# Mixture-of-experts stage after windowed attention: 36 full blocks ahead of the seam blocks instead of 20

**Profiler page.** The page is one execution under the profiler, slowest core; times in us unless marked ns, Lnnn a source line. Parts: engine busy times, 40 slices in busy tenths (PEclk is TensorE's granted clock), DMA queues, the critical chain, the costliest instruction groups (busy, mean ns, idle before and its releaser), DMA issues.

```text
span 443.9 us, 15734 instructions
## 1 busy us (share of the span) xinstructions
PE 382.7 (86%) x5561; PEld 245.6 (55%) x5561; DVE 351.0 (79%) x1271; ACT 308.5 (70%) x674; POOL 278.8 (63%) x364
## 2 busy tenths in 40 slices
PE   8898977999999979979989888978855989998881
PEld 8345443444545535544444444434745979998871
DVE  4678989987798898898898989798752667887761
ACT  2566685798888778778878756561852679888870
POOL 4233447585755798788887866755777600277776
PEclk9999998999999999999999969989886999999998
DMA  9915800000000000000000000102545322233310
GB/s 215 245 47 187 213 1 1 0 1 2 2 0 4 7 21 20 13 21 20 20 20 21 14 26 25 38 25 72 153 134 124 88 50 66 73 89 87 84 43 25
DMA packets 38437, 25.48 MB, mean 57 GB/s; under 512 B 13270, under 2 KB 35800, under 8 KB 38104
## 3 DMA queue, kind: packets, MB, share of 16 engines
q1 hardware_dynamic: 33384, 17.57, 16.4%
q0 software_dynamic: 4096, 6.43, 4.5%
q10 hardware_dynamic: 880, 0.48, 0.7%
HBM read 14.11 MB, written 10.21 MB: 55 GB/s over the span
## 4 chain that ended last, share of the span: by engine, by line
PE 45%; DVE 18%; issue 13%; ACT 9%; POOL 7%; SPq 6%; DVEq 1%; DMA 1%; ACTq 0%; POOLq 0%
PE bank L1769 7%; PE bank L1575 7%; PE bank L1750 6%; PE bank L1496 5%; SPq L509 3%; DVE mx L1228 3%; PE bank L1604 3%; PE bank L1617 3%; PE bank L1593 2%; DVE sm L1236 2%; ACT pt L844 2%; POOL rows_hbm L669 2%; POOL pn L693 2%; DVE gs L1043 2%; PE bank L1578 2%
## 5 line engine op out<-in xcount | busy, mean ns | idle before, releaser
L693 POOL TENSOR_TENSOR pn<-pe_,rs 128x512 f32<-128x512 f32 x64 | 67.4, 1052 | 70.0 <-DVE rs L1239 69.8
L1575 PE MATMUL bank<-aa,bd 64*64 64x256 f32 x512 | 71.2, 395 | 11.9 <-ACT pt L844 8.3
L669 POOL DMA_INDIRECT rows_hbm<-rowb,posu x64 | 64.9, 1014 | 22.2 <-issue 15.7
L710 POOL DMA_INDIRECT out<-bt,oidx x44 | 44.2, 1004 | 45.0 <-DVE bt L1373 34.4
L1578 PE MATMUL bank<-pt,bt 64*64 64x256 f32 x512 | 71.2, 396 | 0.0
L932 ACT ACTIVATE aa<-bank 128x512 f32<-128x512 f32 x91 | 55.0, 604 | 20.4 <-PE bank L1750 19.3
L856 ACT ACTIVATE pe_<-sc 128x512 f32<-128x512 f32 x64 | 40.6, 634 | 40.1 <-DVE sc L1231 33.0
L1228 DVE TENSOR_REDUCE mx<-bank 128x8 f32<-128x512 f32 x64 | 43.9, 685 | 21.6 <-PE bank L1575 21.3
L1575 PEld LDWEIGHTS bank<-aa,bd 64*64 64x64 f32 x512 | 33.8, 134 | 45.7 <-issue 32.7
L816 ACT COPY zs<-bank 128x512 f32<-128x512 f32 x64 | 37.1, 580 | 13.3 <-PE bank L1578 13.2
L1231 DVE TENSOR_TENSOR sc<-bank,mx 128x512 f32<-128x512 f32 x64 | 44.3, 692 | 2.2
(11 more groups left out here) (292 smaller groups left out, 959.8 us busy)
## 6 DMA issues: line engine op xcount, KB each, us to landing
zs<-rows_hbm SPq DMA_DIRECT2D x91, 66.0 KB
wloc<-in_L_conv_w_local SPq DMA_DIRECT2D x2, 1152.0 KB, 8.9
rows_hbm<-zrow SPq DMA_DIRECT2D x1, 1848.0 KB, 15.5
rows_hbm<-zrow SPq DMA_DIRECT2D x28, 66.0 KB
x_sb<-in_x SPq DMA_DIRECT2D x3, 512.0 KB, 10.9
wloc<-in_w SPq DMA_DIRECT2D x1, 1024.0 KB, 5.2
wloc<-in_w_last SPq DMA_DIRECT2D x1, 1024.0 KB, 8.0
rows_hbm<-rowb,posu POOLq DMA_INDIRECT x64, 2.3
```

Source lines behind the costliest of these rows:

```text
L669: nc.gpsimd.indirect_dma_start(out=rows_hbm, out_offset=bass.IndirectOffsetOnAxis(ap=posu[:, t:t + 1], axis=0), in_=rowb[:, t], in_offset= ...
L693: nc.gpsimd.tensor_tensor(pn[:, v % 2, :].rearrange("p (h j) -> p h j", h=HEADS), pe_[:, v % 2], rs[:, v % 2].unsqueeze(2).broadcast_to([P ...
L1575: scored = nc.tensor.matmul(dots[v % 2][same, w * 2 * P:(w + 1) * 2 * P], xq[same, t % 2, 2 * v + w], aa[same, t % 2, :, j0:j0 + WT], star ...
```

**Starting point.**

| | before |
|---|---|
| median of 3 runs | 446.91 us (446.05 to 448.9) |
| the profiled execution's own time | 445.73 us |
| its span in the profile | 443.9 us |
| TensorE (PE) busy | 382.7 us, 86% |
| VectorE (DVE) busy | 351.0 us, 79% |
| ScalarE (ACT) busy | 308.5 us, 70% |
| GpSimd (POOL) busy | 278.8 us, 63% |
| row loads of the expert stage | 91 of 66 KB |
| zero stores behind the classes | 28 of 66 KB |

**Task.**

```python
x = x + conv_block(ln(x))         # q, k, v = x @ w; softmax(q k') v per 8x8 window; + conv3x3(v); @ w_out
t = tokens(x)                     # 8192 x 64
xf = ln(t)
top_w, top_i = top_k(xf @ Wg + bg, 2);  top_w = softmax(top_w)
for e in range(8):
    h = gelu(xf @ W1[e] + b1[e])  # 64 -> 256
    out += w_dense[:, e:e+1] * (h @ W2[e] + b2[e])
t = t + out
```

**Modification.**

- 16 more full blocks go ahead of the seams: 36 full, 27 seam and 28 merged blocks. There are three tables instead of two. The new one (`third_table`, for blocks 20 to 35) is made between the sums of blocks 0 to 8 and read at block 9; the old second one (seams and merged blocks) is made between the sums of blocks 10 to 25 and read at block 35.
- Of the zero stores 8 go out after the load of block 13, and the other 20 one after each load from block 14 on; all 28 went out after the load of block 13.
- The reciprocal roots of tiles 16 to 63 are powers on GpSimd in pieces of 8 tiles, refined on VectorE, instead of square roots on ScalarE and reciprocals on VectorE. W1's folding moves one group later on GpSimd and ScalarE, and two groups later on VectorE; the gate weights are made one operation a step in group 4 instead of in one chain in group 3.
- The wait for the last rows sent moves from the first seam block to block 20, the same load; the weights of merged blocks are taken at 3 a 5 blocks instead of 18 a 25.

```diff
 EARLY = 5
 FIRST = TG * (BATCH[EARLY][0] + BATCH[EARLY][1]) - CLS
-REST = DYN - FIRST
+SECOND = NT - CLS
+REST = DYN - SECOND
 HEAD = 7
-TABLE = FIRST + 5
+TABLES = (None, 9, SECOND - 1)
 SEAMS = CLS - 1
-MERGED = FIRST + SEAMS
+MERGED = SECOND + SEAMS
...
         def taken_by(j):
 
-            if j <= TABLE:
-                return min(j + 1 + HEAD, FIRST)
+            if j < SECOND:
+                return min(j + 1 + HEAD, SECOND)
             if j < MERGED:
-                return FIRST + min(RING - 1, (j - TABLE + 1) * 7 // 10)
-            return min(DYN, FIRST + RING - 1 + (j - MERGED + 1) * 18 // 25)
+                return SECOND + min(RING - 1, (j - SECOND + 1) * 7 // 10)
+            return min(DYN, SECOND + RING - 1 + (j - MERGED + 1) * 3 // 5)
...
-                d, k = full_of(j), j - FIRST
+                d, k = full_of(j), j - SECOND
                 if j == 0:
                     sp.wait_ge(table_ready, 1)
                     sp.wait_ge(sent[0], 16 * (FIRST + CLS))
                 if k == 0:
                     sp.wait_ge(seam_at, 1)
                     sp.wait_ge(tails_zero, 16 * CLS)
+                if d == FIRST:
                     sp.wait_ge(sent[1], 16 * (NT - FIRST - CLS))
-                if d == FIRST:
                     sp.wait_ge(table_ready, 2)
+                if d == SECOND:
+                    sp.wait_ge(table_ready, 3)
                 if d is None and k % GANG == 0:
                     starts = values_of(sp, seamu[0:1, k + 1:min(k + 1 + GANG, CLS)], CLS * SEG)
-                if d is not None and (d - FIRST * (d >= FIRST)) % GANG == 0:
-                    starts = values_of(sp, tbu[0:1, d:min(d + GANG, FIRST if d < FIRST else DYN)], CLS * SEG)
+                if d is not None and d % GANG == 0:
+                    starts = values_of(sp, tbu[0:1, d:d + GANG], CLS * SEG)
                 wait(sp, xt3_done, j - (FAR if j < FIRST else REACH) + 1)
                 if j >= SLOTS:
                     i = j - SLOTS
                     sp.wait_ge(comb_ready, i + 1)
-                    if i < FIRST:
+                    if i < SECOND:
                         sp.wait_ge(stored[i % LANES], 16 * (i // LANES + 1))
-                start = starts[(d if d is not None and d < FIRST else k if d is None else d - FIRST) % GANG]
+                start = starts[(k if d is None else d) % GANG]
                 sp.dma_start(xr[:, j % SLOTS], rows_hbm[bass.ds(start, P), :]).then_inc(row_in[j % SLOTS], 16)
                 if j == FAR - 1:
-                    zero_tails(range(CLS))
+                    zero_tails(range(8))
+                if FAR <= j < FAR + CLS - 8:
+                    zero_tails([j - FAR + 8])
...
+            def first_powers(g, u):
+
+                k = 4 * g + u - 8
+                if k < 0 or QT + k * BT >= NT:
+                    return
+                cols_k = slice(QT + k * BT, QT + (k + 1) * BT)
+                if k == 0:
+                    pool.wait_ge(sq_in, 3)
+                    pool.wait_ge(rows_set, 1)
+                nc.gpsimd.tensor_tensor(rstd[:, cols_k], vc[:, cols_k], half_pow[:], ALU.pow).then_inc(first_power, 1)
...
-                    if is_step(g, 2):
+                    if is_step(g, 3):
                         fold_last(u)
...
-                    if is_step(g, 2) and u == 1:
-
-                        act.wait_ge(sq_in, 3)
-                        nc.scalar.sqrt(vb[:, QT:], va[:, QT:]).then_inc(sq_done, 1)
-                    if is_step(g, 3):
+                    if is_step(g, 4):
 
...
+            def refine(count, lo, hi):
+
+                r, a, b_, v = (t[:, lo:hi] for t in (rstd, va, vb, vc))
+                dve.wait_ge(first_power, (hi - QT) // BT)
+                link(nc.vector.tensor_tensor(b_, r, r, ALU.mult))
+                link(nc.vector.tensor_tensor(a, b_, v, ALU.mult))
+                link(nc.vector.tensor_scalar(a, a, -0.5 * XS, 1.5 * XS, ALU.mult, ALU.add))
+                nc.vector.tensor_tensor(r, r, a, ALU.mult).then_inc(rstd_ready, 1)
...
+            def gate_weights(u):
+
+                if u == 0:
+                    dve.wait_ge(ffn_in, 16 * 3)
+                    nc.vector.tensor_tensor(wg_sb[:], wg_sb[:], wgl_sb[:], ALU.subtract).then_inc(gatew_step, 1)
+                    nc.vector.memset(oh[:, BT], 0.0).then_inc(gatew_ready, 1)
+                    dve.wait_ge(rows_set, 3)
+                    nc.vector.tensor_scalar(rowb[:, :, IDX], rowb[:, :, IDXU].bitcast(U32), 0.0, None, ALU.subtract).then_inc(idxf_ready, 1)
+                dve.wait_ge(gatew_step, max(u, 1))
+                if u == 1:
+                    nc.vector.tensor_scalar(wg_sb[:], wg_sb[:], WS, None, ALU.mult).then_inc(gatew_step, 1)
+                if u == 2:
+                    nc.vector.tensor_copy(wg_hl[:, 0], wg_sb[:]).then_inc(gatew_step, 1)
+                if u == 3:
+                    nc.vector.tensor_tensor(wg_hl[:, 1], wg_sb[:], wg_hl[:, 0], ALU.subtract).then_inc(gatew_ready, 1)
 
...
+            def third_table(part):
+
+                if part == 0:
+                    rlink(nc.vector.tensor_tensor(tbl[:, 3], cnt[:], base, ALU.subtract))
+                    rlink(nc.vector.tensor_scalar(tblu[:, 0], tbl[:, 3], float(P - 1), float(P), ALU.add, ALU.max))
+                if part == 1:
+                    rlink(nc.vector.tensor_scalar(tblu[:, 1], tblu[:, 0], 7, None, ALU.logical_shift_right))
+                    rlink(nc.vector.scalar_tensor_tensor(tbl[:, 8], tblu[:, 1], 1.0, took[:], ALU.subtract, ALU.subtract))
+                    rstep(nc.vector.tensor_copy(tbl[:, 1:3], cst_sb[:, 2:4]))
+                if part == 2:
+                    rlink(nc.vector.tensor_tensor_scan(tbl[:, 4], ones32[:], tbl[:, 8], 0.0, ALU.mult, ALU.add))
+                    rlink(nc.vector.tensor_scalar(tbl[:, 5], tbl[:, 4], jcol, None, ALU.is_le))
+                    rstep(nc.vector.reduce_sum(tcol[:, 0:1], tbl[:, 5], axis=AX.X))
+                if part == 3:
+                    rstep(nc.vector.scalar_tensor_tensor(tbl[:, 0], took[:], float(P), base, ALU.mult, ALU.add))
+                    rlink(nc.vector.tensor_tensor(tbl[:, 6], tbl[:, 5], tbl[:, 8], ALU.mult))
+                    rlink(nc.vector.reduce_sum(tcol[:, 1:2], tbl[:, 6], axis=AX.X))
+                if part == 4:
+                    pick_class(tbl[:, 0:3])
+                if part == 5:
+                    rlink(nc.vector.tensor_tensor(tcol[:, 2:3], jcol, tcol[:, 1:2], ALU.subtract))
+                    rlink(nc.vector.scalar_tensor_tensor(tb[:, 0:1], tcol[:, 2:3], float(P), tb[:, 0:1], ALU.mult, ALU.add))
+                    nc.vector.memset(tb[:, 3:4], 0.0).then_inc(tb_ready, 1)
+                if part == 6:
+                    rlink(nc.vector.tensor_tensor(tbl[:, 5], tbl[:, 8], tbl[:, 4], ALU.subtract))
+                    rlink(nc.vector.tensor_scalar(tbl[:, 5], tbl[:, 5], float(SECOND - FIRST), 0.0, ALU.add, ALU.max))
+                if part == 7:
+                    rlink(nc.vector.tensor_tensor(tbl[:, 5], tbl[:, 5], tbl[:, 8], ALU.min))
+                    rstep(nc.vector.tensor_tensor(took[:], took[:], tbl[:, 5], ALU.add))
+
...
-                if is_step(g, 3):
-
-                    dve.wait_ge(ffn_in, 16 * 3)
-                    link(nc.vector.tensor_tensor(wg_sb[:], wg_sb[:], wgl_sb[:], ALU.subtract))
-                    link(nc.vector.tensor_scalar(wg_sb[:], wg_sb[:], WS, None, ALU.mult))
-                    link(nc.vector.tensor_copy(wg_hl[:, 0], wg_sb[:]))
-                    nc.vector.tensor_tensor(wg_hl[:, 1], wg_sb[:], wg_hl[:, 0], ALU.subtract).then_inc(gatew_ready, 1)
-                    nc.vector.memset(oh[:, BT], 0.0).then_inc(gatew_ready, 1)
-                    dve.wait_ge(rows_set, 3)
-                    nc.vector.tensor_scalar(rowb[:, :, IDX], rowb[:, :, IDXU].bitcast(U32), 0.0, None, ALU.subtract).then_inc(idxf_ready, 1)
...
-                    if is_step(g, 3):
+                    if is_step(g, 4):
+                        gate_weights(u)
...
-                    if is_step(g, 2) and u == 2:
-                        rsqrt(3, QT, NT)
+                    if is_step(g, 2) and u == 1:
+                        refine(3, QT, QT + BT)
+                    if is_step(g, 4) and u == 0:
+                        refine(4, QT + BT, NT)
...
-                if FIRST < j < MERGED:
+                if SECOND < j < MERGED:
                     seam_sum(j - 1)
                 if MERGED <= j < BLOCKS - 1:
                     begin(j + 1)
                 second_sum(j)
-                if j in (0, 2, 4):
-                    second_table(j // 2)
-                if j in (TABLE - 6, TABLE - 4, TABLE - 3):
-                    second_table({6: 3, 4: 4, 3: 5}[TABLE - j])
-                if j == TABLE:
-                    read_table(1)
+                if j < 6:
+                    third_table(j)
+                if j in (7, 8):
+                    third_table(j - 1)
+                if j in range(10, 28, 3):
```

(74 more changed lines are left out.)

1 line of the change is left out of this document (removed).

**Estimate beforehand.** The prediction took TensorE's stop behind the zero-store burst as the largest cost; 10.3 + 1.0 - 3.5 + 2.3 + 1.2 - 2.0 + 2.5 = 11.8 us less, 435 us from 446.9, range 429 to 441.

**Effect.** The edit saved 2.8% of the run time.

| | before | after |
|---|---|---|
| median of 4 runs each | 447.61 us (446.05 to 448.9) | 433.15 us (432.94 to 434.25) |
| the profiled execution's own time | 445.73 us | 434.25 us |
| its span in the profile | 443.9 us | 432.5 us |
| first GELU of the expert stage, from the span's start | 313.7 us | 311.7 us |
| from there to the end | 130.2 us | 120.8 us |

The ratio is 0.9717, 95% interval 0.9669 to 0.9766. Later, beside the last experiments, the changed kernel took 432.55 us against 446.71 us, ratio 0.9695, interval 0.9638 to 0.9751. So the change takes 10 to 16 us off, most likely 13 to 14.

What follows compares the result with a forecast made beforehand.

Steps and rivals of the forecast that it cites:

- The stop, with the slow clock behind it: Expert stage: TensorE's 10.3 us stop on a load behind 28 zero stores goes, and about 1 us of slow clock.
- Given back by the interleaved stores: Sync queue, twenty blocks: load and store 1.49 us against 1.09 us a block, 8.0 us less 4 to 5 lead: 3.5.
- Sixteen blocks moved to a cheaper stage: Expert stage: sixteen blocks move from merged, 1.23 us each, to plain: 16 times 0.14, 2.3 us less.
- a smaller backlog of GpSimd's output stores: End of expert stage: 28 output stores of 1.25 us follow merged blocks instead of 44, about 1.2 us less.
- the price of a plain block: Expert stage: 36 matmul records a block, 330 of them in 10.00 us busy, make 1.09 us a block.
- The extra table: First nine expert blocks: some 20 short dependent VectorE operations between them, estimated at 2 us more.
- The attention part: Attention groups 2 to 5: moved powers and weight folding remove most of TensorE's 4.1 us wait on ScalarE copies: 2.5 us.
- The way to a slower kernel: Interleaved zero stores take 1.95 us each, twenty loads come 1.6 us a block late: 459 us; slower by over 1% 0.02.

**Why the prediction was right.**

The time was forecast as 435 us with a range of 429 to 441, and came out at 433.15 us (432.55 us in the second measurement). The main cause was the one named: 28 zero stores in one burst on the sync queue held TensorE back once, for 10.3 us, in front of block 14's rows. The queue of the kernel before, and TensorE's first transpose of those rows:

```profile
305.51 9.11 SPq L534 DMA_DIRECT2D zs<-rows_hbm  x14
315.18 20.43 SPq L509 DMA_DIRECT2D rows_hbm<-zrow  x28
335.80 22.91 SPq L534 DMA_DIRECT2D zs<-rows_hbm  x23
...
337.90 0.32 PE L1732 MATMUL bank<-ident,zs 128*64 128x128 f16 x2 [10.33 <-DMA zs<-rows_hbm]
```

With every zero store taken out of the expert stage of the kernel before (the same rows zeroed at the kernel's start), it took 435.74 us against 445.65. Term by term, each size read from one or two executions:

- **The stop, with the slow clock behind it, forecast 11.3 us less.** Measured 10.1 us: from the first GELU of the expert stage to the end it takes 130.2 us before, and 120.1 us with no zero stores. The clock was there: from 337.9 to 341 us, right after the stop, the granted clock was 0.51 as a mean (1.2 GHz), with 60 matmul records in 3.1 us, where each of the next four us, at 1.00 (2.4 GHz), had 40 to 44; so some 1.6 us went to it. In the changed kernel the clock stays at 1.00 from 326 to 350 us. Stop and clock together are 11.9 us and the whole only 10.1, so something came back: TensorE's idle time for which the profile names no cause grew from 5.7 to 9.4 us without the zero stores, and what it is stays open. Putting the burst back into the changed kernel made it 439.5 us, 5 to 7 us of loss; the rest is hidden there, as the extra table makes the blocks come later and the loads behind the burst go unhindered.
- **Given back by the interleaved stores, forecast 3.5 us.** Measured 1.4 to 2.4 us, changed kernel against changed kernel without zero stores (120.8 and 119.8 against 118.4 us from first GELU to end). A load and a store took more of the queue than forecast, 1.64 us a pair (20 loads from 318.6 to 349.8 us), not 1.49. But the loads started with more lead: block 14's load was issued at 318.6 us, and TensorE came for its rows only at about 328. And the blocks themselves ran at 1.29 us, not 1.09, so the queue lost less on each. The loss just used up the lead: TensorE waited 0.6 us for rows. The margin is thin. In another execution of the same code, up to the merged blocks, it waited 5.3 us for rows, and block 35 came 4.5 us later than without zero stores.
- **Sixteen blocks moved to a cheaper stage, and a smaller backlog of GpSimd's output stores behind them, forecast 2.3 and 1.2 us less.** Measured together 1.2 us less; the step that failed is the price of a plain block. Where the blocks were taken away the forecast was right: from the last seam block's GELU to the end it takes 42.7 us instead of 63.3 (both kernels without zero stores), 20.6 us less, against 16 times 1.23 and 1.2, 20.9 us. Where they were put they cost more: blocks 13 to 35 take 26.4 us, and blocks 13 to 19 took 7.0, so sixteen more cost 19.5 us and not 16 times 1.09, 17.4 us. The 1.09 us was read from 340 to 350 us, right after the stop, where the weights of all 20 plain blocks were already copied. With 36 plain blocks weights are still being copied and a table made meanwhile (ScalarE is busy for 9.14 us of the 10, not 6.78), and they take 1.20 us each even without zero stores.
- **What sets the merged stage is the output stores.** The forecast read this stage as blocks of 1.23 us with a backlog of stores behind them. The chain of stores explains it alone: in the changed kernel 28 of them start from 395.07 to 429.83 us, 1.29 us apart, with 0.30 us idle before each but the first. How much of the stage comes after the last GELU says little, 7.3 to 10.8 us in the traces; the stage as a whole is 63.1 to 64.0 us in six traces with 44 merged blocks, and 42.3 to 42.7 us in six with 28. With four stores left out, 5.1 us of work, it took 39.9 us, some 2.6 us less, and GpSimd idled for 2.6 us more than usual; so it was 2.5 us behind at that point, some 60% of the way through the merged blocks.
- **The extra table, forecast 2.0 us more.** Measured 2.0 to 2.4 us: blocks 0 to 12 take 16.5 us instead of 14.1, and 16.4 instead of 14.3 without zero stores. TensorE waits 1.9 us for VectorE's sums there. Making the table's parts 0 to 4 twice cost about 3 us more (435.7 us).
- **Not in the sum: the seam blocks got 2.0 us faster** (33.8 to 31.8 us, both without zero stores). Before, the second table was made and read inside the seam blocks, and GELU 26 to 27 took 3.4 us, in which ScalarE waited 2.1 us for the table; now it is ready before them, and no GELU of the seam blocks comes more than 1.8 us after the one before when the zero stores are out. This, the moved blocks with their backlog and the extra table were forecast together as 1.5 us less, and the rearrangement without zero stores measures 1.7 us less: the net is right because an unforeseen gain stood in for the mis-sized price, which is luck.
- **The attention part, forecast 2.5 us less.** Alone it made the kernel 442.33 us against 446.45, some 4 us. The reason given was only half of it: with the powers moved alone the time was that of before (ratio 0.9991), and the gain came only when W1's folding and the gate weights left group 3 too. TensorE's busy time from 55 to 87 us rose from 26.5 to 27.7 us with the powers, and to 30.6 us with all three. What the folding does alone was not run.

With these, 4 us of the attention and 9.4 to 10.4 us of the expert stage make 13 to 14 us, which is what the times show. The way to a slower kernel, stores of 1.95 us each, did not come: the longest interleaved store took 1.5 us to issue (1.7 us in another execution of the same code), and the median stayed at 0.33.

Why spread at all behind 36 blocks? The spread stores and the 36 full blocks need each other. Spreading the stores over the loads of blocks 14 to 19 with 20 full blocks changed nothing (ratio 0.998), since block 19's rows stood behind 26 of the same 28 stores. Without zero stores the 36 blocks gave only 1.7 us. Together they gave 9.4 to 10.4 us.

**What to carry to other kernels.**

A burst of stores in a queue that also carries loads costs up to its length less the loads' lead: here 20.4 us of burst stopped TensorE for 10.3. Spreading it helped only when the work that needs the stores was put off far enough, so the order of the work had to change with it. Sending the stores from another engine's queue would be the other way out; no run tried it. Read the cost of a unit of work where it will stand, not where it runs best: a stretch just after a stop has its operands ready and shows a pace that no steady stretch reaches. And a fixed chain at the end, here one indirect store each 1.28 us, caps what faster blocks in front of it can give: look at the stage as a whole, since the part behind the last block moves from one execution to the next.

**What the runs showed of the hardware.**

- A dynamic store (one whose address is known only at run time) on the sync queue took 332 ns to issue, as a median, with its source in SBUF, and 517 to 539 ns with source and destination in HBM, at the same 66 KB; 28 in a row took 20.4 and 23.2 us. Fewer, larger packets did not make up for it; whether the issue or the reads from HBM cost the 5.5 us was not told apart.
- GpSimd issues an indirect store each 1.28 us, 0.97 us and 0.30 us behind it; single ones took up to 1.47 us. In the changed kernel it did so without a longer pause from the row scatter at 304.6 us to the last plain block's store at 370.8 us.
- In the kernel before, after 10.3 us without work, TensorE's granted clock was at its lower level (a mean of 0.51, 1.2 GHz) from 337.9 to 341 us, with TensorE busy throughout, and at 1.00 (2.4 GHz) after that. In the changed kernel it stayed at 1.00 from 326 to 350 us.
